# Statistics of the next image cut into thirteen pieces and moved; mode outputs kept in two forms; an inverse transform on four tiles

## The chip, the cores and the metric

One NeuronCore of a Trainium2 chip runs one program. The time is that of the program on the device in microseconds (us), the median of three runs. Every run of this kernel does the same work in the same order.

## The reference, cut to what matters

```python
# x: (8, 256, 256, 64) f32; _gn: group norm over H, W and 2 channels
# layer 0: spectral convolution of the 32x32 lowest modes at either end of the H axis
u_ft = jnp.fft.rfft2(_gn(x), axes=(1, 2))
top = einsum('bxyi,ioxy->bxyo', u_ft[:, :32, :32], w_pos)
bot = einsum('bxyi,ioxy->bxyo', u_ft[:, 224:, :32], w_neg)
x = x + irfft2(out_ft holding top and bot, zero elsewhere)
# layer 1: 3x3 convolution, 64 channels to 64, pad 1
x = x + conv(_gn(x), kernels)
```

The second group norm needs the mean and the variance of x plus layer 0's result. The kernel never sums over those pixels: it takes them from the modes, as weighted sums of products of x's modes with the output's and of squares of the output's, added to sums made of x.

## The kernel before, in words

Three phases follow each other, each a block of five instruction streams (TensorE = PE, VectorE = DVE, ScalarE = ACT, GpSimd = POOL, and SyncE = SP, which issues most DMAs). There is no planner: every engine runs its list in the order written, and semaphores order the engines.

**Phase A** (`phase_a`) reads x once, makes its 64 x 32 modes per image and channel and its sums, and stores the modes (`modes_x`). The change doesn't touch it.

**Phase M** (`phase_m`) multiplies modes by weights. It walks 16 tiles of 4 x 32 modes. Per tile DVE builds the stationary operand `st`: 32 columns per mode, of which columns 0 to 7, 8 to 15 and 16 to 23 hold three forms of the 8 images' modes (L593 to L596: scaled with sign, the halves swapped, and the first one negated) and the rest are zero. PE runs 128 small matmuls per tile, each 32 output partitions wide, on four column tiles in turn (`tq`, L563). ACT copies the result to `ot`, POOL stores three forms to `modes_o` (L621). The weights, 4 MB a transfer, alternate between two buffers; SP and ACT issue them.

**Phase B** (`phase_b`) runs 256 blocks, 32 for each image, 8 output rows each; k is the block, kb its number within the image. One block is, in PE's order: two `y_bank` (transposes of x plus the second step of the inverse transform, L819 and L825), then four `product` (the convolution, 18 matmuls each, fp16 in a high and a low part, L851). Between products 1 and 2 stands whatever else a block carries:

- In 16 blocks of an image a `t_bank` (L799), the first step of the inverse transform: kb 0 to 7 make the second half of this image's rows, kb 19 to 26 (`T_LATER`) the first half of the next one's. One bank is 8 matmuls, each 64 output partitions wide, two column tiles taking turns. The stationary operand is a strided slice of `om`, which holds the output's modes twice, in two forms (`om[:, 0]` and `om[:, 1]`), one per half of the 64 outputs.
- At kb 12 and 13 two `turn_modes` each (four transposes, L770), at kb 17 and 18 the small matmuls of the statistics (`group_sums`, `norm_sums`).

ACT's order in a block is `take_y` twice (L942), `take_m1` (L957), `high` twice (L952), then `t_high` (L933), loads (`load_om`, `load_xm`), `take_modes` (L912, L914), `roots`, `high_weights`. DVE's order is `take(k-1, 2)` (L1136), `sums`, `take(k-1, 3)`, `sums` (L1112, L1113), `low` twice (L1117), `t_low` if there is a t_bank (L1101), `take(k, 1)` (L1131, L1132), and last a piece of the next image's statistics, if this block has one. POOL does `diffs` twice (L1185) and `add_mean` (L1193).

The pieces are eight functions, `terms_rest` to `centre`, due after `take(k, 1)` of kb 14, 15, 16, 17, 18, 19, 28 and 29 (`PIECES_AT`). They turn the mode products into sums, mean, variance, scale factors, and the next image's weights. Within a piece nearly every instruction waits for the one before (`Chain`: each instruction adds to a semaphore and the next one waits for it).

What a product of the next block must have: bank CV + 1 of PSUM emptied by `take(k, 1)`, and both `low` of block k done (`z_lo`):

```python
pe.wait_ge(z_lo, 2 * k + (2 if last_block else 3) + SLOT)   # product 0, L836
pe.wait_ge(out_evac, k * NV + i)                            # product i, L841
```

Of the kernel before, what the change touches and what calls it, by code (L numbers as in the profile page):

```python
# [29 lines left out]
ALU = mybir.AluOpType  # L30
# [28 lines left out]
def constants():  # L59
# [18 lines left out]
    put("eh", np.concatenate([np.cos(a), -np.sin(a)], 0))  # L78
# [13 lines left out]
    put("sgnh", np.where(p < C, 0.5, -0.5))  # L92
# [3 lines left out]
class Chain:  # L96
# [415 lines left out]
def phase_m(nc, w_pos, w_neg, modes_x, modes_o, ps, con, con_in, dev0, room, w_first):  # L512
# [5 lines left out]
    with ExitStack() as ctx:  # L518
# [49 lines left out]
        def _(dve):  # L568
            nc.vector.memset(rstd[:, 5, 0:1], 0.0).then_inc(o_done, KC + GIVEN)
            nc.vector.memset(rstd[:, 5, 1:2], 0.0).then_inc(o_evac, 8)  # L570
            step = Chain(dve, norm_step, 0, 10)
            step(nc.vector.memset(st[:, :, :, 3 * B:], 0.0))
# [11 lines left out]
            step(nc.vector.tensor_scalar(rstd[:, 2, :], rstd[:, 1, :], -1.0, None, ALU.mult))  # L584
            step.end()
            with dve.Fori(0, NM // 2) as t:
                for u in range(2):
# [6 lines left out]
                    nc.vector.tensor_tensor(cols(2), xs[:, u, :, :], scale(2), ALU.mult)  # L594
# [18 lines left out]
        def _(pool):  # L613
# [22 lines left out]
def phase_b(nc, x, out, modes_x, modes_o, ps, con, con_in, ident, ones, halves, taps, w_sq, mean0, dev0, fi_hi, fi_lo):  # L636
# [31 lines left out]
    with ExitStack() as ctx:  # L668
        sb = lambda name, shape, dt=F32: ctx.enter_context(nc.sbuf_tensor(name, shape, dt))
        sem = lambda name: ctx.enter_context(nc.semaphore(name))  # L670
        om = sb("b_om", [P, 2, NKY, C])
# [18 lines left out]
            ("a_rest", "a_ky0", "a_mirror", "a_dc", "part", "dc", "mean", "mean_d", "var", "sd", "sigma",  # L690
             "w1", "w2", "fro", "froot", "f", "sigma_f",
             "rstd0", "rstd1", "inv_f0", "inv_f1", "neg_inv_f0", "neg_inv_f1"))}
        of = lambda name, bn: col[f"{name}{bn % 2}"]
        om_in, xm_in = sem("om_in"), sem("xm_in")
        x_in = [sem(f"bx_in{u}") for u in range(XU)]
        oc_turned, oc_evac = sem("oc_turned"), sem("oc_evac")
        part_ready, group_done, var_ready, sd_ready = map(sem, ("part_ready", "group_done", "b_var_ready", "sd_ready"))
        sig_done, fro_ready, froot_ready = map(sem, ("sig_done", "fro_ready", "froot_ready"))
        mean_ready, mrow_done, om_fixed, next_ready = map(sem, ("mean_ready", "mrow_done", "om_fixed", "next_ready"))
        f_ready, next_wh_ready = sem("f_ready"), sem("next_wh_ready")  # L700
# [12 lines left out]
        STEPS = 36  # L713
# [26 lines left out]
        def _(sync):  # L740
# [6 lines left out]
            sync.wait_ge(om_in, 64)  # L747
# [13 lines left out]
        def _(pe):  # L761
            def turn_modes(bn, q):
                if q == 0:
                    pe.wait_ge(om_in, bn * 64 + 64)
                    pe.wait_ge(t_lo, bn * NTB + GIVEN)
                if q >= 2:
                    pe.wait_ge(oc_evac, bn * NOT + (q - 1))
                for i in range(4):
                    ky = 8 * q + 2 * i
                    last = nc.tensor.transpose(ps[:, S0 + q % 2, i * P:(i + 1) * P],  # L770
                                               om[:, 0, ky:ky + 2, :].rearrange("p y c -> p (y c)"), ident)
                last.then_inc(oc_turned, 1)

            def group_sums(bn):
                pe.wait_ge(part_ready, bn + 1 + GIVEN)
                nc.tensor.matmul(ps[:, S0, 0:1], con("pair_all"), col["part"], start=True, stop=True)
# [9 lines left out]
            def t_bank(bn, hf, q):  # L786
# [80 lines left out]
            for k in range(NBLK):  # L867
# [3 lines left out]
                for i in range(NP):  # L871
                    product(k, i)
                    if i == 1:
                        turn = next_image_at(k, TURN)
                        if turn is not None:
                            for q in range(NOT // 2):
                                turn_modes(b + 1, NOT // 2 * turn + q)
# [14 lines left out]
        def _(act):  # L892
            def load_om(bn, piece):
                form, ri = divmod(piece, 2)
                act.wait_ge(t_done, bn * NTB + GIVEN)
                act.dma_start(om[NKX * ri:NKX * ri + NKX, form, :, :].rearrange("p y o -> p (y o)"),
                              modes_o[form + ri, bn]).then_inc(om_in, 16)
# [19 lines left out]
            def roots(bn):  # L917
                act.wait_ge(var_ready, bn + 1)
                nc.scalar.activation(col["sd"], col["var"], ACT.Sqrt).then_inc(sd_ready, 1)
                act.wait_ge(fro_ready, bn + 1)  # L920
                nc.scalar.activation(col["froot"], col["fro"], ACT.Sqrt).then_inc(froot_ready, 1)

            def high_weights(bn):
                act.wait_ge(f_ready, bn + 1)
                nc.scalar.activation(wh[bn % 2][:, :, :, :], taps[:, :, :, :], ACT.Copy, scale=col["f"]).then_inc(next_wh_ready, 1)

# [32 lines left out]
            for piece in range(4):  # L959
                load_om(0, piece)  # L960
# [4 lines left out]
            roots(0)  # L965
# [7 lines left out]
            for k in range(NBLK):  # L973
# [11 lines left out]
                piece = next_image_at(k, LOAD_OM)  # L985
                if piece is not None:
                    load_om(b + 1, piece)
                turn = next_image_at(k, TURN)
                if turn is not None:
                    for q in range(NOT // 2):  # L990
                        take_modes(b + 1, NOT // 2 * turn + q)
                if next_image_at(k, (ROOTS,)) is not None:
                    roots(b + 1)
# [4 lines left out]
        def _(dve):  # L998
# [4 lines left out]
            def terms_rest(bn, step):  # L1003
# [218 lines left out]
```

## Time and profile before

| | |
|---|---|
| median of three runs | 2946.51 us (2945.62 to 2946.72) |
| the profiled execution | 2947.7 us, of which the span from first to last instruction is 2946.0 us |
| PE busy | 2607.9 us (89%), 30635 matmuls |
| PE weight loads | 2234.9 us (76%) |
| DVE busy | 2529.0 us (86%), 3759 instructions |
| ACT busy | 1608.7 us (55%) |
| POOL busy | 1127.3 us (38%) |
| granted TensorE clock, mean over the span | 0.96 |

The table's shares are means over three phases with different limits, so the rows below go by stretch: a row of the view by windows gives, for one stretch of the span, each engine's busy time in us with its number of instructions, the granted clock (1.00 is 2.4 GHz, 0.50 is 1.2 GHz), the busy share of the DMA engines and the GB/s. In the view by time, a row gives the start and the length in us, engine, line and operation, what it writes and reads, how many equal instructions are merged, and in brackets the idle time of the engine just before and what ended it. One f32 matmul shows as two records.

### The profile page before, as it was taken

The page shows a single profiled execution, that of the slowest core. Times are in us where ns is not written, and L with a number is a line of the kernel's source. Part 1 is how long each engine was busy: PE and PEld are TensorE (multiplying, and loading weights), DVE is VectorE, ACT ScalarE, POOL GpSimd, SP SyncE. Part 2 cuts the span into 40 slices and gives each one's busy share as a digit, 9 for nine tenths or more (in the row PEclk, how much of TensorE's full clock was granted, in tenths as well). Part 3 has the DMA queues.
Part 4 walks back from the last instruction along what each step waited for, and adds up shares of the span by engine and source line. Part 5 has one row for each costly group of instructions (what it writes and reads, how often), then busy time and mean ns, then how long its engine had stood idle before and what let it go on. Part 6 is the DMA issues. An engine that isn't in the chain of part 4 may idle for free.

```text
span 2946.0 us, 74739 instructions
## 1 busy us (share of the span) xinstructions
PE 2607.9 (89%) x30635; PEld 2234.9 (76%) x30635; DVE 2529.0 (86%) x3759; ACT 1608.7 (55%) x2075; POOL 1127.3 (38%) x903
## 2 busy tenths in 40 slices
PE   5999997445489899999989998999999899999999
PEld 1443433344379899899989998998999899989998
DVE  5777775644389999999999999999999999999998
ACT  4677764111256456555556565555556556555654
POOL 3344333212034444434444343444344444434444
PEclk9999999678689999999999999999999999999999
DMA  9999997999627455645645574565547446645553
GB/s 279 331 327 316 302 304 198 312 357 359 159 73 173 111 136 135 165 123 130 173 115 137 130 176 120 126 154 139 136 123 187 115 116 156 154 123 128 138 150 109
DMA packets 1141840, 530.03 MB, mean 180 GB/s; under 512 B 541332, under 2 KB 1131156, under 8 KB 1138452
## 3 DMA queue, kind: packets, MB, share of 16 engines
q1 hardware_dynamic: 1095092, 437.41, 55.6%
q10 hardware_dynamic: 37760, 58.72, 6.8%
q0 software_dynamic: 8672, 29.37, 2.7%
q8 instruction: 237, 3.88, 0.5%
q14 instruction: 79, 0.65, 0.1%
HBM read 370.25 MB, written 155.19 MB: 178 GB/s over the span
## 4 chain that ended last, share of the span: by engine, by line
issue 35%; POOL 22%; DVE 8%; PE 8%; ACT 0%; POOLq 0%; DVEq 0%; ACTq 0%
POOL b_vb L1185 14%; POOL b_m L1193 8%; PE ps L851 6%; DVE b_zl L1117 2%; PE ps L825 1%; PE ps L819 1%; DVE b_ob L1131 1%; DVE b_ob L1136 1%; DVE b_vb L1112 1%; DVE b_xm L1007 1%; DVE b_ob L1132 1%; DVE b_vb L1113 1%; ACT b_zh L952 0%; DVE b_xm L1017 0%; PE ps L799 0%
## 5 line engine op out<-in xcount | busy, mean ns | idle before, releaser
L1185 POOL TENSOR_TENSOR b_vb<-b_yb 128x512 f32<-128x512 f32 x512 | 545.2, 1085 | 1199.2 <-ACT b_yb L942 1080.7
L1117 DVE SCALAR_TENSOR_TENSOR b_zl<-b_vb,b_sc,b_zh 128x1024 f16<-128x1024 f32 x512 | 659.6, 1313 | 62.9 <-ACT b_zh L952 54.6
L851 PE MATMUL ps<-b_wh,b_zh 128*128 128x192 f16 (+2 forms) x6080 | 628.3, 240 | 63.3 <-DVE b_ob L1136 46.3
L952 ACT ACTIVATE b_zh<-b_vb,b_sc 128x1024 f16<-128x1024 f32 x512 | 576.4, 1144 | 189.4 <-DVE b_vb L1113 181.3
L851 PE MATMUL ps<-b_wl,b_zh 128*128 128x192 f16 (+2 forms) x6080 | 624.1, 239 | 0.0
L851 PE MATMUL ps<-b_wh,b_zl 128*128 128x192 f16 (+2 forms) x6080 | 623.8, 239 | 0.0
L851 PEld LDWEIGHTS ps<-b_wh,b_zh 128*128 128x128 f16 x6080 | 493.8, 98 | 120.1 <-DVE b_ob L1136 51.2
L942 ACT ACTIVATE b_yb<-ps 128x512 f32<-128x512 f32 x512 | 305.5, 598 | 494.3 <-PE ps L825 485.8
L851 PEld LDWEIGHTS ps<-b_wl,b_zh 128*128 128x128 f16 x6080 | 499.0, 99 | 24.8
L851 PEld LDWEIGHTS ps<-b_wh,b_zl 128*128 128x128 f16 x6080 | 498.7, 98 | 24.8
L1136 DVE SCALAR_TENSOR_TENSOR b_ob<-ps,b_sc,b_ob 128x512 f32<-128x512 f32 x512 | 382.9, 748 | 22.5 <-PE ps L851 0.5
L1193 POOL TENSOR_TENSOR b_m<-b_m,b_mrow 128x512 f32<-128x512 f32 x256 | 342.0, 1336 | 86.2 <-ACT b_m L957 86.2
L819 PE MATMUL ps<-cst,b_xt 128*128 128x128 f32 x2048 | 318.2, 278 | 11.5 <-issue 7.4
L825 PE MATMUL ps<-fi_hi,b_th 128*128 128x256 f32 x1024 | 308.3, 323 | 0.0
L957 ACT ACTIVATE b_m<-ps,b_sc 128x512 f32<-128x512 f32 x256 | 175.9, 687 | 209.3 <-PE ps L851 181.9
L385 ACT ACTIVATE a_sq<-room 128x2048 f32<-128x2048 f32 x120 | 227.1, 1909 | 86.9 <-DVE a_red L415 35.5
L825 PE MATMUL ps<-fi_lo,b_th 128*128 128x256 f32 x1024 | 264.8, 281 | 0.0
L497 POOL TENSOR_TENSOR a_acc<-a_acc,a_sq 128x2048 f32<-128x2048 f32 x40 | 182.0, 4550 | 211.0 <-ACT a_sq L385 211.0
L337 PE MATMUL ps<-room,cst 128*64 128x512 f32 x1024 | 239.0, 604 | 23.1 <-DMA room<-x 23.1
L819 PEld LDWEIGHTS ps<-cst,b_xt 128*128 128x128 f32 x2048 | 227.9, 142 | 12.2 <-issue 12.2
L1112 DVE TENSOR_TENSOR b_vb<-b_yb,ps 128x256 f32<-128x256 f32 x512 | 210.7, 411 | 3.1 <-ACT b_yb L942 2.8
L1113 DVE TENSOR_TENSOR b_vb<-b_yb,ps 128x256 f32<-128x256 f32 x512 | 212.6, 415 | 0.0
(158 smaller groups left out, 3019.7 us busy)
## 6 DMA issues: line engine op xcount, KB each, us to landing
room<-x SPq DMA_DIRECT2D x256, 512.0 KB, 5.7
b_xt<-x SPq DMA_DIRECT2D x256, 512.0 KB, 6.7
out<-b_ob SPq DMA_DIRECT2D x256, 512.0 KB
b_om<-modes_o ACTq DMA_DIRECT2D x32, 512.0 KB, 6.4
modes_o<-m_o POOLq DMA_DIRECT2D x64, 192.0 KB, 6.3
modes_x<-a_xc POOLq DMA_DIRECT2D x8, 1024.0 KB, 5.9
room<-L_conv_w_pos_r SPq DMA_DIRECT2D x2, 4096.0 KB, 31.1
room<-L_conv_w_pos_i ACTq DMA_DIRECT2D x2, 4096.0 KB, 35.7
```

Of the source, the lines that this page charges most:

```text
L337: last = nc.tensor.matmul(ps[64 * g:64 * g + 64, n % 2, :], fw[:, j, :], xt[:, n % NX, 8 * g:8 * g + 8, C * j:C * j + C], start=(j == 0), ...
L819: nc.tensor.matmul(ps[:, bank, k * W + jj * P:k * W + (jj + 1) * P], xt[:, m % XU, j, r:r + 2, :].rearrange("p r c -> p (r c)"), ident, is ...
L825: last = nc.tensor.matmul(ps[:, bank, k * W:(k + 1) * W], th[:, r:r + 2, :].rearrange("p r c -> p (r c)"), f[:, :], start=False, stop=(f i ...
L851: last = nc.tensor.matmul(ps[:, CV + i, (row + q0) * C:(row + q1) * C], z[:, pair % RING, part, :], w[:, part, q0:q1, :].rearrange("p q o ...
L942: nc.scalar.activation(yb[:, g % 2, :, 1:1 + W], ps[:, Y0 + g % 2, :].rearrange("p (k w) -> p k w", k=2), ACT.Copy).then_inc(y_evac, 1)
L952: nc.scalar.activation(z_slot(zh, g), v_slot(g), ACT.Copy, scale=of("rstd", g // NY)).then_inc(z_hi, 1)
L1112: v.tensor_tensor(vb[:, g % 4, :, 2, :], even, odd, ALU.add)
L1113: v.tensor_tensor(vb[:, g % 4, :, 3, :], even, odd, ALU.subtract).then_inc(v_sum, 1)
L1117: v.scalar_tensor_tensor(z_slot(zl, g), v_slot(g), of("rstd", g // NY), z_slot(zh, g), ALU.mult, ALU.subtract).then_inc(z_lo, 1)
L1136: v.scalar_tensor_tensor(side, bank, scale, side, ALU.mult, ALU.add).then_inc(out_evac, 1)
L1185: nc.gpsimd.tensor_tensor(vb[:, g % 4, :, 0:2, :], cols[:, :, :, 0:PH], cols[:, :, :, 1:1 + PH], ALU.subtract)\
L1193: nc.gpsimd.tensor_tensor(rows, rows, mrow[k // NB % 2][:, :].unsqueeze(1).broadcast_to([P, RB, C]), ALU.add)\
```

## The change

- The pieces of the statistics become thirteen, at kb 9 to 14, 16, 17, 19 and 28 to 31, and stand after `sums` and before `low` instead of after `take(k, 1)`. A piece waits only where it needs a result (`start`, `settle`).
- `terms_rest` and `sum_rest` (two passes over 1984 elements per partition) become `cross(0)` to `cross(3)`, one pass over 448 or 512 elements each. The squares of the output's modes are summed by ACT in `take_modes`, five `Square` activations per image that write in place to PSUM; `turn_modes` and `take_modes` go one by one at kb 8 to 11 and wait for these squares. The eleven partial sums are weighted and added in one instruction.
- ACT scales the centre weights (`wc`) in `high_weights`, now at kb 29; DVE did so in `centre`.
- Phase M makes, multiplies and stores two forms instead of three; `om` holds one form for each of two images in turn, so its loads are 2 of 512 KB per image instead of 4, at kb 2 and 3 instead of 8 to 11. `xm` is loaded at kb 0 and 5 instead of 4 and 6.
- `t_bank` has 16 matmuls, 32 output partitions wide, on four column tiles, with a second copy of the cosine and sine table in the constants, instead of 8 matmuls 64 wide. First-half banks stand at kb 20 to 27.

```diff
-        LOAD_XM, LOAD_OM, TURN = (4, 6), (8, 9, 10, 11), (12, 13)
-        GROUP, NORMS, ROOTS, HIGH_W = 17, 18, 19, 27
-        PIECES_AT = (14, 15, 16, 17, 18, 19, 28, 29)
-        T_LATER = 19
+        LOAD_XM, LOAD_OM, TURN = (0, 5), (2, 3), (8, 9, 10, 11)
+        GROUP, NORMS, ROOT_SD, ROOT_FRO, HIGH_W = 15, 18, 18, 20, 29
+        PIECES_AT = (9, 10, 11, 12, 13, 14, 16, 17, 19, 28, 29, 30, 31)
+        T_LATER = 20
...
# phase M
-                    nc.vector.tensor_tensor(cols(2), xs[:, u, :, :], scale(2), ALU.mult)
...
-                    pool.dma_start(o_v[n, tq], ot[32 * tq:32 * tq + 3 * B, u, :, :]).then_inc(o_stored[u], 16)
+                    pool.dma_start(o_v[n, tq], ot[32 * tq:32 * tq + 2 * B, u, :, :]).then_inc(o_stored[u], 16)
...
# PE, t_bank
-                        last = nc.tensor.matmul(ps[64 * half:64 * half + 64, S0 + t_slot(bn, hf, q), i * HH:(i + 1) * HH],
-                                                om[:, :, :, c].rearrange("p f y -> p (f y)"), con("eh")[:, hf * HH:(hf + 1) * HH],
-                                                start=True, stop=True)
+                        for f in range(2):
+                            lo = 64 * half + 32 * f
+                            last = nc.tensor.matmul(ps[lo:lo + NKY, S0 + t_slot(bn, hf, q), i * HH:(i + 1) * HH],
+                                                    om[bn % 2][:, :, c], eh[:, f, hf * HH:(hf + 1) * HH],
+                                                    start=True, stop=True)
...
# ACT, end of take_modes
+                act.wait_ge(oc_evac, bn * NOT + (q + 1))
+                acc = terms[:, bn % 2, q:q + 1]
+                if q == 0:
+                    rest = ps[0:C, S0, P:]
+                    nc.scalar.activation(rest, rest, ACT.Square, accum_out=acc[0:C])
+                    low, acc = ps[C:P, S0, :], acc[C:P]
+                else:
+                    low = ps[:, S0 + q % 2, :]
+                nc.scalar.activation(low, low, ACT.Square, accum_out=acc).then_inc(squares_done, 1)
...
# ACT, end of high_weights
+                for r in range(2):
+                    half = slice(C * r, C * r + C)
+                    last = nc.scalar.activation(wc[half, :, :], taps[half, 2:4, 1 + r, :], ACT.Copy, scale=col["f"][half])
+                last.then_inc(wc_made, 1)
...
# DVE
+            def cross(q):
+                def piece(bn, step):
+                    acc = terms[:, bn % 2, 4 + q:5 + q]
+                    ky = slice(8 * q + (q == 0), 8 * q + 8)
+                    dve.wait_ge(oc_evac, bn * NOT + (q + 1))
+                    if q == 0:
+                        dve.wait_ge(xm_in, bn * 32 + 32)
+                    step.start(v.scalar_tensor_tensor(xm[:, :, ky], xm[:, :, ky], 1.0, oc[:, :, ky], ALU.mult, ALU.mult, accum_out=acc))
+                return piece
...
+            def whole_part(bn, step):
+                acc = terms[:, bn % 2, :]
+                step.settle()
+                step(v.scalar_tensor_tensor(xm[:, :, 0], xm[:, :, 0], 1.0, oc[:, :, 0], ALU.mult, ALU.mult, accum_out=acc[:, 8:9]))
+                dve.wait_ge(squares_done, bn * NOT + NOT)
+                step(v.scalar_tensor_tensor(xm[:, 0, 0:11], acc[:, :], 1.0, con("part_weights"), ALU.mult, ALU.mult,
+                                            accum_out=col["part"]))
                 v.memset(sc[:, 47:48], 0.0).then_inc(part_ready, 1)
...
# DVE, the loop over blocks
                 for g in new[1:]:
                     sums(g)
+                piece = next_image_at(k, PIECES_AT)
+                if piece is not None:
+                    pieces[piece](b + 1, step)
                 for g in new:
                     low(g)
                 if t_bank_at(k):
                     t_low(*t_bank_at(k))
                 take(k, 1)
-                piece = next_image_at(k, PIECES_AT)
-                if piece is not None:
-                    pieces[piece](b + 1, step)
```

The other new pieces are `column0` (five instructions on 1 to 64 elements), `moments` (4), `variance` (3), `fix_modes` (3), `scales` (5), `scales_rest` (6), `weights` (one pass over 1024 elements and one over 128) and `centre` (two copies and two differences of 128 elements on 64 partitions).

## Rows read from the trace of the kernel before

**Rows 1.** View by windows: phase M (columns as in the section on the profile).

```profile
519.00:775.00 256.00, 122.36 (x4096) 114.28 (x4096) 133.71 (x77) 39.86 (x66) 53.10 (x82) 0.77 0.94 314
```

**Rows 2.** View by windows from one L1131 to a later one (columns PE, PEld, DVE, ACT, POOL).

```profile
1187.96:1195.11 7.15, 7.15 (x91) 6.84 (x89) 6.61 (x11) 3.96 (x5) 3.32 (x3) 1.00 0.76 191
1140.41:1148.79 8.38, 8.38 (x106) 7.88 (x105) 8.10 (x12) 5.12 (x7) 3.34 (x3) 1.00 0.47 114
1292.16:1300.36 8.20, 8.20 (x106) 7.71 (x104) 8.00 (x13) 5.07 (x8) 3.35 (x3) 1.00 0.44 108
1209.47:1225.61 16.14, 16.14 (x199) 15.47 (x196) 13.42 (x22) 12.50 (x22) 6.63 (x6) 1.00 0.58 145
1225.61:1283.96 58.35, 51.77 (x600) 48.33 (x598) 56.83 (x106) 28.63 (x38) 24.53 (x19) 0.97 0.44 111
1347.37:1366.06 18.69, 15.71 (x175) 14.50 (x173) 18.25 (x33) 8.36 (x10) 7.82 (x6) 0.91 0.42 108
1115.55:1381.97 266.42, 255.53 (x3075) 240.83 (x3074) 254.38 (x405) 154.94 (x211) 111.32 (x96) 0.99 0.56 140
```

**Rows 3.** View by time, one block without extra work, 1188 to 1196 us.

```profile
1188.62 0.74 DVE L1132 SCALAR_TENSOR_TENSOR b_ob<-ps,b_sc,b_m 128x512 f32<-128x512 f32 x1
...
1190.67 0.61 PE L851 MATMUL ps<-b_wh,b_zh 128*128 128x192 f16 x6
...
1191.63 1.28 POOL L1193 TENSOR_TENSOR b_m<-b_m,b_mrow 128x512 f32<-128x512 f32 x1 [0.30 <-ACT b_m L957]
...
1192.63 2.56 DVE L1117 SCALAR_TENSOR_TENSOR b_zl<-b_vb,b_sc,b_zh 128x1024 f16<-128x1024 f32 x2 [0.44 <-ACT b_zh L952]
...
1195.79 0.60 ACT L942 ACTIVATE b_yb<-ps 128x512 f32<-128x512 f32 x1 [2.16 <-PE ps L825]
```

**Rows 4.** View by time, DVE, the first image's statistics: POOL is idle.

```profile
797.56 2.23 DVE L1010 SCALAR_TENSOR_TENSOR b_xm<-b_xm,b_oc 128x1984 f32<-128x1984 f32 x1
...
799.83 0.27 DVE L1014 SCALAR_TENSOR_TENSOR b_xm<-b_xm,b_oc 128x64 f32<-128x64 f32 x1
...
802.88 0.16 DVE L1029 TENSOR_SCALAR b_sc<-ps 128x1 f32<-128x1 f32 x1 [1.11 <-PE ps L777]
...
809.84 1.28 DVE L1074 SCALAR_TENSOR_TENSOR b_wl<-taps,b_sc,b_wh 128x1024 f16<-128x1024 f32 x1 [1.22 <-ACT b_wh L925]
```

**Rows 5.** View by time, the second image's L1007 and POOL beside it.

```profile
1226.96 4.02 POOL L1185 TENSOR_TENSOR b_vb<-b_yb 128x512 f32<-128x512 f32 x2 [3.55 <-ACT b_yb L942]
...
1227.11 2.98 DVE L1007 SCALAR_TENSOR_TENSOR b_xm<-b_xm,b_oc 128x1984 f32<-128x1984 f32 x1
```

**Rows 6.** View by time, PE: one t_bank, and a run of phase M's matmuls.

```profile
1119.07 1.18 PE L799 MATMUL ps<-cst,b_om 128*64 128x128 f32 x16
...
623.15 5.50 PE L563 MATMUL ps<-m_w,m_s 128*32 128x64 f32 x187 [3.04 <-DMA m_w<-L_conv_w_pos_i]
```

**Rows 7.** View by windows: within that run of phase M.

```profile
622.00:627.00 5.00, 3.85 (x140) 3.86 (x144) 4.99 (x3) 0.65 (x2) 2.29 (x4) 1.00 1.06 289
```

**Rows 8.** View by time, ACT: take_modes at kb 12, and the table load before phase M's root.

```profile
1215.95 0.77 ACT L912 ACTIVATE b_oc<-ps 64x256 f32<-64x256 f32 x2
1216.73 0.80 ACT L914 ACTIVATE b_oc<-ps 64x256 f32<-64x256 f32 x2
...
519.92 1.28 ACT L602 ACT_TABLE_LOAD   x1 [8.52 <-PEq L240]
```

**Rows 9.** The page's costliest groups: phase A's squares on ACT.

```profile
L385 ACT ACTIVATE a_sq<-room 128x2048 f32<-128x2048 f32 x120 | 227.1, 1909 | 86.9 <-DVE a_red L415 35.5
```

**Rows 10.** View by line (busy us, mean ns, idle before): phase M's third form, t_bank's records.

```profile
L594 DVE TENSOR_TENSOR m_s<-m_x,m_rstd 128x1024 f32<-128x1024 f32 x16 | 33.9, 2121 | 0.0
...
L799 PE MATMUL ps<-cst,b_om 128*64 128x128 f32 x2048 | 150.9, 291 | 3.6 <-DVE b_th L1101 1.6 <-DVE b_sc L1050 1.3
```

**Rows 11.** View by time: phase M's wait for weights, and phase B's first take_modes.

```profile
597.75 5.56 PE L563 MATMUL ps<-room,m_s 128*32 128x64 f32 x192 [15.74 <-DMA room<-L_conv_w_pos_i]
...
788.78 0.77 ACT L912 ACTIVATE b_oc<-ps 64x256 f32<-64x256 f32 x2 [24.26 <-PE ps L770]
```

More of the change, by code:

```diff
@@ L670, in phase_b @@
         sem = lambda name: ctx.enter_context(nc.semaphore(name))
-        om = sb("b_om", [P, 2, NKY, C])
+        om = [sb(f"b_om{i}", [P, NKY, C]) for i in range(2)]
         xm = sb("b_xm", [P, NKX, NKY])
@@ L875, in _ @@
                         if turn is not None:
-                            for q in range(NOT // 2):
-                                turn_modes(b + 1, NOT // 2 * turn + q)
+                            turn_modes(b + 1, turn)
                         if next_image_at(k, (GROUP,)) is not None:
@@ L892, in _, with load_om @@
         def _(act):
[L893 to L897, printed above, removed]
+            def load_om(bn, ri):
+                if bn >= 2:
+                    act.wait_ge(t_done, (bn - 1) * NTB + GIVEN)
+                act.dma_start(om[bn % 2][NKX * ri:NKX * ri + NKX, :, :].rearrange("p y o -> p (y o)"),
+                              modes_o[ri, bn]).then_inc(om_in, 16)
             def load_xm(bn, piece):
@@ L957, in take_m1 @@
                 nc.scalar.activation(m1[:, :], ps[:, CV, :], ACT.Copy, scale=of("inv_f", k // NB)).then_inc(m1_evac, 1)
-            for piece in range(4):
-                load_om(0, piece)
+            for ri in range(2):
+                load_om(0, ri)
             for piece in range(2):
@@ L984, in _ @@
                     load_xm(b + 1, piece)
-                piece = next_image_at(k, LOAD_OM)
-                if piece is not None:
-                    load_om(b + 1, piece)
+                ri = next_image_at(k, LOAD_OM)
+                if ri is not None:
+                    load_om(b + 1, ri)
                 turn = next_image_at(k, TURN)
                 if turn is not None:
[L990 to L993, printed above, removed]
+                    take_modes(b + 1, turn)
+                if next_image_at(k, (ROOT_SD,)) is not None:
+                    root_sd(b + 1)
+                if next_image_at(k, (ROOT_FRO,)) is not None:
+                    root_fro(b + 1)
                 if next_image_at(k, (HIGH_W,)) is not None:
@@ new lines, in column0 @@
+            def column0(bn, step):
+                acc = terms[:, bn % 2, :]
+                step.settle()
+                step.start(v.tensor_tensor(col["dc"], oc[:, 0, 0:1], xm[:, 0, 0:1], ALU.add))
+                step.start(v.tensor_tensor(acc[:, 10:11], oc[:, 0, 0:1], oc[:, 0, 0:1], ALU.mult))
+                step.start(v.scalar_tensor_tensor(xm[:, 1:32, 1], oc[:, 1:32, 0], 2.0, oc[:, 63:32:-1, 0],
+                                                  ALU.mult, ALU.mult, accum_out=acc[:, 9:10]))
+                step.settle()
+                step.start(v.scalar_tensor_tensor(xm[:, :, 0], xm[:, :, 0], 4.0, oc[:, :, 0], ALU.mult, ALU.add))
@@ L1136, in take @@
                     v.scalar_tensor_tensor(side, bank, scale, side, ALU.mult, ALU.add).then_inc(out_evac, 1)
-            pieces = (terms_rest, sum_rest, sum_ky0, moments, fix_modes, scales, weights, centre)
+            pieces = (cross(0), cross(1), cross(2), cross(3), column0, whole_part, moments, variance, fix_modes,
+                      scales, scales_rest, weights, centre)
             v.memset(sc[:, 46:47], 0.0).then_inc(y_done, YG)
```

147 lines of the change are left out of this document (72 added, 75 removed).

## The prediction

> **What bounds the kernel now.** I went first to the view by windows, by phase: phase M is 256 us with its DMA engines 94% busy [rows 1], and the 256 blocks after it are the rest of the time behind phase A, which the change leaves alone. Then I cut one image into blocks by DVE's first instruction of `take(k, 1)` (L1131), and asked of each kind of block which engine is full [rows 2]. A block without extra work lasts 7.15 us and PE is busy all 7.15 of it, DVE 6.61: PE is the bound. A block with a t_bank lasts 8.38 us where PE leads (PE 8.38, DVE 8.10); where DVE is behind it comes down to 8.20, and that is what DVE needs with no wait for others: 8.00 busy and 0.20 of handshakes with itself. Two blocks with two turn_modes each last 16.14, so one turn costs PE (16.14 - 14.30)/4 = 0.46. The third look is where blocks are longer than PE asks: the six behind the pieces of kb 14 to 19 last 58.35 us, of which DVE is busy 56.83 and PE only 51.77; PE's need would be 4 x 7.15 + 2 x 8.38 = 45.4. The two behind the pieces of kb 28 and 29 last 18.69 against 14.30. That is 13.0 + 4.4 = 17.4 us an image in which DVE's statistics are the bound; about 1.4 of it comes back, since blocks in which DVE catches up run below PE's 8.38 and 7.15.
>
> So PE's own need of an image is 16 x 7.15 + 16 x 8.38 + 4 x 0.46 = 250.3, 250.5 with the few small statistics matmuls, against a period of 266.42. **No more than 15.9 us an image can be gained without touching PE, and only in seven images** (the eighth has no next one).
>
> **What a late DVE costs.** DVE may be late without PE noticing. In the plain block `take(k, 1)` ends at 1188.62 + 0.74 = 1189.36 and the product that needs its bank starts at 1190.67 [rows 3]: 1.31 us to spare. And in each plain block DVE regains 7.15 - 6.61 - 0.20 = 0.35 (taken as 0.36), in one with a turn 0.80, in a t_bank block 0.18. So I carry a lag from block to block: add the piece, take off what is regained, and what is over 1.31 stalls PE. A piece inside the 0.44 us in which DVE waits for ACT before `low` [rows 3] is within that regained time, not on top of it. Before, pieces of 2 to 4 us stood in six blocks running, and each overran.
>
> **The new pieces.** DVE needs 2.23 us for 1984 elements, 0.27 for 64, 0.16 for one [rows 4], so 1.05 ns an element. cross(0), 448 elements, is 0.63 and 0.04 for reading the sum, 0.67; the other three 0.73. column0: five instructions, 0.85 with two waits on itself; whole_part 0.8; moments 0.6; variance 0.55; fix_modes 0.65; scales 0.8; scales_rest 0.9; weights 1.28 [rows 4] + 0.37; centre 1.2. These small ones are estimates from 0.16 an instruction and some 0.04 a wait. Together 11.9 us against 17.4 and the part hidden before. In a block in which DVE is on time, POOL's add_mean runs to 1191.63 + 1.28 = 1192.91 [rows 3], and a piece would start at 1192.19 (1192.63 - 0.44); L1007 shows what that does: POOL's two instructions and DVE's pass, begun 0.15 us apart, took 4.02 together and DVE 2.98 instead of 2.23 [rows 4, 5]. So I add up to 0.5 to a piece that comes with no lag, less where DVE is late already and POOL is done.
>
> The lag after each block, in us: kb 9 0.40, 10 0.46, 11 0.46, 12 0.90, 13 1.31 (stall 0.1), 14 1.31 (0.4), 15 0.55 (PE's group_sums lengthen this block), 16 0.79, 17 0.98, 18 0.22, 19 0.82; the eight t_bank blocks take it to 0; kb 28 0.97, 29 1.31 (0.2), 30 1.31 (1.3, the 1.65 of weights), 31 1.31 (0.8). Stalls: 2.9. I take 4.5, because POOL may also meet a late piece. Lower bound 0, upper: 0.75 (2.98 - 2.23) on each of thirteen pieces, some 9.8 of which about 7 isn't absorbed, 11.5 in all.
>
> **ACT's part.** A turn's take_modes is 0.77 + 0.80 [rows 8]; phase A's Square takes 1.91 for 2048 elements [rows 9], so one of 512 is about 0.6, with the read of its sum 0.7. 2.3 to 2.4 us a turn, 3.0 for the first, which squares in two parts. ACT is idle 2.16 us before take_y [rows 3], 2.6 in a block that the turn lengthens, and DVE reads that copy only after `take(k-1, 2)`, some 0.9 later. Covered; without the cover it would be 0.4 in one block an image. high_weights with the two scalings is 1.7 and fits the same 2.16. The loads of om and xm are fewer and move to blocks in which ACT issues nothing else; nothing waits behind them.
>
> **The t_bank.** Before, 16 records in 1.18 us, two column tiles in turn [rows 6]; less one record's own 0.29 [rows 10] that is 0.89 over seven starts of a pair, 127 ns a pair with the first one's slow start in it. After, 32 records on four tiles. Phase M runs four tiles of 32: 5.50 us for 192 records (187 recorded), less 0.29 by 191 is 27 ns, so 109 ns a group of four, at a granted clock of 1.00 [rows 6, 7]. If a group with 128 moving columns takes that, or a pair's time, eight groups cost what eight pairs cost: 0. Lower bound, eight times 127 - 109: -0.14 a bank. Upper bound: phase M's groups have half the moving columns, and if their time were four streams sharing the room of two, a group of t_bank would take 218 and a bank 8 x 0.11 = 0.9 more. I take 0: a pair of 64 weight columns and a group of four of 32 both bring 128 weight columns, and both take 109 to 127 ns, so the weights are the likelier cause.
>
> **Phase M and the way into phase B.** The third form goes: 16 x 2.1 us of DVE [rows 10], and a third of the bytes that POOL stores, 64 x 64 KB = 4.2 MB. PE waits for weights 15.74 us in such a tile [rows 11], so DVE's part shows little: two of its passes before the first matmul, 3 to 4 us. The bytes stand in a phase with DMA 94% busy at 314 GB/s [rows 1]: 13 us if all were on the path. I take 8 for both, bounds 2 and 15. Into phase B, ACT waits 24.26 us up to the first take_modes [rows 11], 12 of them for loads of 3 MB, now 2: 3 off. The squares add 3 on ACT, but DVE's two long passes (2 x 2.23) go between the turns, and its weights are shorter by 1: 3 off. Together 6, bounds 2 and 9.
>
> **Sum.** An image 250.5 + 4.5 = 255.0, 11.4 less; seven are 80. With 14 in front: 94. From the profiled execution's 2947.7 that gives 2854, and 2853 on the median, which stands 1.2 below it.
>
> **Rivals.**
>
> (a) *POOL's turn.* The pieces move from behind `take(k, 1)`, where POOL begins its diffs, to a place where add_mean runs. If each loses 0.75 to POOL, an image takes 250.5 + 11.5 = 262.0, seven gain 31, and the time is 2947 - 45 = 2902, or 2890 if half of the pieces do. For it: the row of L1007. Against it: a late DVE finds POOL done. The Trainium skill, page "VectorE: DVE Perf Modes", section "Two Vector instructions with no wait between them", says that an instruction with two SBUF inputs reads one "through the second SBUF read interface, shared with GpSimd". L1007 has two such inputs, and its row agrees; cross, column0 and weights have them too.
>
> (b) *ACT's tables.* Rows show one table load of 1.28 us on ACT, before phase M's Sqrt [rows 8], after a phase of Square. Here Square and Sqrt take turns in each image. If they don't share a table, two loads an image go into ACT's 2.16, and the one at kb 8 stands on top of 3.0: 1 to 2 us an image, so 2853 + 12 = 2865. The Trainium skill, "ScalarE: Activation LUTs", section "Table sets: the hidden batching unit", asks to batch by set and lists no Square beside Sqrt; by its 2.66 us a switch ACT would spend 43 us more in eight images. Which functions share a set no row shows.
>
> (c) *Four tiles at the price of two pairs*, the one that ends slower. With 0.9 more a bank, PE's need is 250.3 + 14.4, an image 269.4, 3.0 over the old period; seven are 21, the last image's eight banks 7, the first eight 7, less 14: 2968. It decides from about 0.73 a bank, where 128 banks eat the 94. For it: phase M's groups take 110 ns at both clocks though at 1.00 their 64 columns need half of that. Against it: the equal weight columns, as above.
>
> (d) *Nothing on the path.* If PE were the bound throughout, all this would be 0 to 15 us. The 58.35 against 45.4 speaks against it.
>
> **Chances.** Main case 0.62, its own range 2828 to 2880; (a) 0.17; (b) 0.10; (c) 0.08; (d) 0.03. Time 2853. Range 2826 to 2897: below is all stalls gone in most images with the high end in phase M, above (a). This kernel's measurement tells a change from none at 0.2%, 5.9 us: faster 0.90, the same 0.03, slower 0.07.
>
> **What would show it.** Right: image period near 255; plain blocks at 7.15 with a piece in them; L1131 to L1131 above 8 us only at t_banks and kb 29 to 31; a t_bank of 32 records in 1.1 to 1.2 us; phase M near 248. Wrong: t_bank blocks over 8.6 (c); pieces with rows 0.5 to 1 us above the lengths given here and periods of 7.6 to 8.5 at kb 9 to 19 (a); table loads in phase B (b). An ACT that ends take_modes so late that take_y waits would prove the cover false.

## The result, and the profile after

The changed kernel takes 2874.36 us (median of 4 runs, 2873.82 to 2875.38) against 2946.61 for the kernel before beside it: a ratio of 0.9753 [0.9741, 0.9765]. 2853 was forecast; the time is inside the range, 21 us above the forecast. But the two large parts of the sum, the blocks and what lies ahead of them, came out far from what was written, in opposite directions. By stages, read from the profiled executions ("A" ends where SP issues the first transfer of weights; "change-over" is from there to the start of phase M; "blocks" is from the first to the last `take(k, 1)`; the last column is the best version, found by the experiments below):

| us | before | after | difference | after, 224 bytes ahead of `room` |
|---|---|---|---|---|
| phase A | 476.5 | 498.1 | +21.6 | 475.0 |
| change-over | 42.8 | 46.4 | +3.6 | 41.9 |
| phase M | 255.8 | 272.2 | +16.4 | 247.1 |
| way into phase B | 72.2 | 62.5 | -9.7 | 62.4 |
| blocks | 2092.0 | 1986.4 | -105.6 | 1981.7 |
| span | 2946.0 | 2872.2 | -73.8 | 2814.7 |

The blocks gain 106 where 80 were forecast. What lies ahead of them loses 32 where 14 were to be gained, and 21.6 of that in phase A, which does the same work in both kernels.

**The blocks.** The view by windows from one `take(k, 1)` (now L1171) to a later one, as in [rows 2]: the second image, a plain block with a piece in it (kb 13), a block with one turn and a piece (kb 12), and a t_bank block.

```profile
1132.14:1383.66 251.52, 250.69 (x3330) 236.74 (x3328) 245.70 (x399) 160.38 (x223) 109.01 (x97) 1.00 0.64 144
1227.60:1234.76 7.16, 7.16 (x90) 6.85 (x89) 7.02 (x17) 4.18 (x5) 3.31 (x3) 1.00 0.94 194
1219.97:1227.60 7.63, 7.63 (x94) 7.32 (x93) 7.53 (x13) 4.11 (x6) 3.32 (x3) 1.00 0.40 98
1303.51:1311.88 8.37, 8.37 (x123) 7.85 (x122) 8.15 (x12) 5.22 (x7) 3.44 (x3) 1.00 0.61 144
```

An image takes 251.52 instead of 266.42, and PE is busy for 250.69 of it. The plain block has a piece and still lasts 7.16, PE's own need; so does the block with a turn (7.15 + 0.46 = 7.61). Two of the last blocks of an image are over it, 8.20 at kb 30 and 7.77 at kb 31 in the mean of six images. On the page DVE's share of the chain that ended last fell from 8% to 2%.

**The t_bank** costs nearly the same on four tiles, 0.05 us less: by time and by line, against 1.18 us [rows 6] and 150.9 us in all [rows 10].

```profile
1315.53 1.13 PE L808 MATMUL ps<-cst,b_om 128*32 128x128 f32 x32
...
L808 PE MATMUL ps<-cst,b_om 128*32 128x128 f32 x4096 | 144.6, 283 | 0.7 <-DVE b_sc L1087 0.7
```

**Phase A.** The view of the DMA queues from 20 to 470 us, in phase A in both kernels. The row GB/s gives 40 equal slices, that of q1, SP's queue, its packets, MB, and the time that they took as a share of 16 engines, and the last the median us from issue to landing. Before:

```profile
GB/s 347 343 341 344 338 343 317 337 333 325 331 336 347 347 347 217 358 335 346 325 181 362 337 344 330 191 349 334 346 331 220 268 332 344 336 305 232 334 273 0
...
q1 hardware_dynamic: 264140, 133.17, 98.8%
...
room<-x SPq DMA_DIRECT2D x252, 512.0 KB, 5.7
```

And after:

```profile
GB/s 291 291 290 290 291 291 291 290 290 291 287 313 301 290 290 290 290 323 290 290 290 290 323 290 290 290 290 309 305 290 290 290 290 323 290 290 290 290 323 290
...
q1 hardware_dynamic: 250806, 126.45, 112.0%
...
room<-x SPq DMA_DIRECT2D x241, 512.0 KB, 7.2
```

Before, the loads of x run at some 340 GB/s and stop now and then, when `room` has no free place. After, they never stop, at 290. The same loads have become slower: in the same 450 us fewer bytes took more of the DMA engines' time, and the loads are now the bound of the phase. Who waits for them is in the page's costliest groups, first PE's matmuls before, then PE's and ACT's after, where [rows 9] has ACT waiting for DVE:

```profile
L337 PE MATMUL ps<-room,cst 128*64 128x512 f32 x1024 | 239.0, 604 | 23.1 <-DMA room<-x 23.1
...
L344 PE MATMUL ps<-room,cst 128*64 128x512 f32 x1024 | 241.7, 605 | 56.6 <-DMA room<-x 54.7
L392 ACT ACTIVATE a_sq<-room 128x2048 f32<-128x2048 f32 x120 | 227.0, 1908 | 111.1 <-DMA room<-x 70.6
```

The engines work as long as before (Square 1908 ns, 1909 before), but PE is idle for 56.6 us ahead of these matmuls, 23.1 before, and ACT for 111.1 instead of 86.9.

**Phase M** is 16 us longer though it stores a third less. The view by windows, in answer to [rows 1]: DVE's busy time is down from 133.71 to 102.92 as forecast, the DMA engines are as full as before (0.97, and 0.94 in [rows 1]), but at 280 GB/s instead of 314.

```profile
544.00:816.00 272.00, 121.67 (x4096) 114.39 (x4096) 102.92 (x60) 39.89 (x66) 48.22 (x82) 0.75 0.97 280
```

### The profile page after: what moved, and what is told of

Same layout as the page of the kernel before. It is cut to its first block, busy times and chain, and to the rows that moved or that the text cites. A ratio compares the mean times of both kernels' runs of the same rounds, so it can differ in the third digit from the quotient of the medians.

```text
span 2872.2 us, 78866 instructions
## 1 busy us (share of the span) xinstructions
PE 2576.3 (90%) x32683; PEld 2204.6 (77%) x32683; DVE 2431.6 (85%) x3694; ACT 1651.9 (58%) x2171; POOL 1107.6 (39%) x903
## 4 chain that ended last, share of the span: by engine, by line
issue 36%; POOL 26%; PE 8%; DVE 2%; POOLq 0%; DVEq 0%; ACT 0%; ACTq 0%
POOL b_vb L1226 16%; POOL b_m L1234 10%; PE ps L860 6%; PE ps L834 1%; PE ps L828 1%; DVE b_zl L1157 0%; PE ps L808 0%; POOLq L1224 0%; DVE b_vb L1152 0%; DVE b_ob L1176 0%; DVE b_ob L1171 0%; DVE b_th L1141 0%; DVE b_ob L1172 0%; DVE b_vb L1153 0%; DVE b_wl L1116 0%
## 5 line engine op out<-in xcount | busy, mean ns | idle before, releaser
L1226 POOL TENSOR_TENSOR b_vb<-b_yb 128x512 f32<-128x512 f32 x512 | 529.1, 1054 | 1104.7 <-ACT b_yb L968 1104.7
L978 ACT ACTIVATE b_zh<-b_vb,b_sc 128x1024 f16<-128x1024 f32 x512 | 586.7, 1162 | 45.3 <-DVE b_vb L1153 28.2
L344 PE MATMUL ps<-room,cst 128*64 128x512 f32 x1024 | 241.7, 605 | 56.6 <-DMA room<-x 54.7
L392 ACT ACTIVATE a_sq<-room 128x2048 f32<-128x2048 f32 x120 | 227.0, 1908 | 111.1 <-DMA room<-x 70.6
L344 PEld LDWEIGHTS ps<-room,cst 128*64 128x64 f32 x1024 | 66.0, 137 | 204.1 <-issue 131.0
L1152 DVE TENSOR_TENSOR b_vb<-b_yb,ps 128x256 f32<-128x256 f32 x512 | 211.1, 412 | 3.7 <-ACT b_yb L968 2.9
## 6 DMA issues: line engine op xcount, KB each, us to landing
room<-L_conv_w_pos_i ACTq DMA_DIRECT2D x2, 4096.0 KB, 38.5
m_w<-L_conv_w_pos_i ACTq DMA_DIRECT2D x2, 4096.0 KB, 42.3
```

What stands on the lines that cost most here:

```text
L344: last = nc.tensor.matmul(ps[64 * g:64 * g + 64, n % 2, :], fw[:, j, :], xt[:, n % NX, 8 * g:8 * g + 8, C * j:C * j + C], start=(j == 0), ...
L392: nc.scalar.activation(to, xt[:, n % NX, :, :].rearrange("p r e -> p (r e)"), ACT.Square).then_inc(sq_done, 1)
L978: nc.scalar.activation(z_slot(zh, g), v_slot(g), ACT.Copy, scale=of("rstd", g // NY)).then_inc(z_hi, 1)
L1152: v.tensor_tensor(vb[:, g % 4, :, 2, :], even, odd, ALU.add)
L1226: nc.gpsimd.tensor_tensor(vb[:, g % 4, :, 0:2, :], cols[:, :, :, 0:PH], cols[:, :, :, 1:1 + PH], ALU.subtract)\
```

## The experiments

**Where `room` begins.** The change gives the constants more columns: 6664 bytes per partition become 7728, and every tile that is laid behind them moves. `room`, which takes all of x in phase A and every other tile of weights in phase M, began at byte 30464 of a partition, 119 x 256; now it begins at 31520, 1056 bytes further on and 32 past 123 x 256. The second cosine and sine table, 1024 bytes, would by this count alone have left it on a multiple of 256; the other 32 come with the eleven columns of `part_weights`, where one column stood. No run has only one of the two. Six kernels differ from one of the two by an unused tile ahead of `room` and by nothing else:

```diff
         fi_lo = sb("fi_lo", [P, W], F32R)
+        sb("gap", [P, 56])      # 224 bytes; 8: 32 bytes, 24: 96 bytes
```

In the kernel before it stands in the same place, with 8, 16 or 64 columns. What was expected:

> The changed kernel with 32 unused bytes per partition after fi_lo, so that room, m_w and b_xt start on multiples of 64 bytes again, as in the kernel before; in the changed kernel the larger table of constants put them 32 bytes off. Theory A (a DMA that lands off a multiple of 64 bytes in SBUF takes longer per packet): phase A back from 498 to about 477 us, phase M about 20 shorter, blocks as in the changed kernel (image 251.5), total 2826 to 2834. Rival H (the DMAs are slower for a reason that SBUF addresses don't touch: where x and the modes lie in HBM, the size of the constants, the chip): 2872 to 2876, phase A 498.

> The kernel before with the same 32 bytes, which put room, m_w and b_xt 32 bytes off. Theory A: phase A 476 to about 498, phase M about 20 longer, total 2985 to 2995, though nothing of the change is in it. Rival H: 2945 to 2948.

> The kernel before with 64 bytes: every tile moves, but stays on a multiple of 64 (no longer of 256). Theory A with a step of 64: 2945 to 2948. If the step is 128 or 256 bytes: phase A longer, total 2955 to 2995. Rival H: 2945 to 2948.

> The changed kernel with 224 unused bytes: room, m_w and b_xt start on multiples of 256 bytes, as in the kernel before. Every layout tried so far that leaves those multiples has phase A at 498 us instead of 477, whichever kernel. Theory A256 (what counts is a multiple of 256): phase A 476 to 478, phase M 245 to 256, total 2822 to 2835. Rival U (the layout of before is fast for another reason, and any other is slow): 2870 to 2876.

> The changed kernel with 96 bytes: the three tiles on a multiple of 128, not of 256. If the step is 128: as f1, 2822 to 2835. If it is 256: 2870 to 2876, phase A 498. Rival U: 2870 to 2876.

> The kernel before with 256 bytes: all tiles moved, the three still on multiples of 256. Theory A256: 2945 to 2949. Rival U: 2995 to 3005, phase A 498.

| kernel and gap | `room` at a multiple of | time, us (ratio to before) | phase A | phase M |
|---|---|---|---|---|
| before | 256 | 2946 | 476.5 | 255.8 |
| before, 32 bytes | 32 | 3003.5 (1.0185 [1.0168, 1.0202]) | 497.7 | 279.4 |
| before, 64 | 64 | 2998.9 (1.0177 [1.0160, 1.0194]) | 498.0 | 276.6 |
| before, 256 | 256 | 2945.9 (1.0001 [0.9991, 1.0010]) | 474.9 | 256.9 |
| after | 32 | 2874.4 (0.9753 [0.9741, 0.9765]) | 498.1 | 272.2 |
| after, 32 | 64 | 2872.5 (0.9745 [0.9729, 0.9761]) | 498.4 | 271.3 |
| after, 96 | 128 | 2864.6 (0.9724 [0.9708, 0.9740]) | 496.8 | 266.3 |
| after, 224 | 256 | 2817.3 (0.9568 [0.9552, 0.9584]) | 475.0 | 247.1 |

The first theory, a step of 64 bytes, fell with 32 bytes more in the changed kernel and with 64 in the kernel before: neither is fast. Multiples of 256 are, in both kernels and, of the places tried, only they; 128 gives back 10 us, most of it in phase M. 32 unused bytes cost the kernel before 57 us, and 224 bring the changed one 57. A part of this is in the blocks, whose loads move too: they take 9.5 us longer in the kernel before with 32 bytes, 4.1 with 64, and 4.7 less in the changed one with 224. The expectations left that out, and these three times lie 4 to 9 us outside what was expected. **That is the version that beats both: 2817.25 us** (2816.43 to 2819.92). From its page:

```profile
L345 PE MATMUL ps<-room,cst 128*64 128x512 f32 x1024 | 239.3, 605 | 22.5 <-DMA room<-x 22.5
...
room<-x SPq DMA_DIRECT2D x256, 512.0 KB, 5.7
room<-L_conv_w_pos_r SPq DMA_DIRECT2D x2, 4096.0 KB, 29.4
room<-L_conv_w_pos_i ACTq DMA_DIRECT2D x2, 4096.0 KB, 34.6
m_w<-L_conv_w_pos_r SPq DMA_DIRECT2D x2, 4096.0 KB, 32.4
m_w<-L_conv_w_pos_i ACTq DMA_DIRECT2D x2, 4096.0 KB, 36.7
```

and the same of the changed kernel without the gap:

```profile
room<-L_conv_w_pos_r SPq DMA_DIRECT2D x2, 4096.0 KB, 33.7
room<-L_conv_w_pos_i ACTq DMA_DIRECT2D x2, 4096.0 KB, 38.5
m_w<-L_conv_w_pos_r SPq DMA_DIRECT2D x2, 4096.0 KB, 37.5
m_w<-L_conv_w_pos_i ACTq DMA_DIRECT2D x2, 4096.0 KB, 42.3
```

The load of x in the kernel before with 32 unused bytes:

```profile
room<-x SPq DMA_DIRECT2D x256, 512.0 KB, 7.2
```

The Trainium skill, page "DMA: Bandwidth & Descriptors", section "How a descriptor splits into AXI transactions", says that a transaction reads at most 256 bytes and "must start from a 256B-aligned address". By that rule, as an estimate, a piece of 512 bytes is two transactions where it begins on a multiple of 256 and three where it doesn't, whether off by 32, 64 or 128. x goes into `room` in pieces of two pixels of 64 channels, 512 bytes, and the traces agree: a load takes 7.2 us at all three, 5.7 or 5.8 on a multiple. The page speaks of reads; here the place that is written to was moved, and no trace counts transactions. So that the address decides is shown, and why it does is not.

**Is it the DMA's target, or the tiles that engines use?** One kernel keeps `room` on its multiple and moves the rest by 32 bytes: phase A's tiles that only engines write, and phase M's second buffer of weights `m_w` with all behind it.

```diff
+        sb("a_gap", [P, 8])
         sq = sb("a_sq", [P, 3, RC * 2 * C])
...
+        sb("m_gap", [P, 8])
         wt_rest = sb("m_w", [P, C, 2 * MC])
```

> The changed kernel with 224 bytes ahead of `room`, and 32 bytes more behind it: ahead of phase A's tiles that only engines write (`a_sq` on) and ahead of phase M's `m_w`. `room`, which takes all of x in phase A and every other tile of weights in phase M, stands on a multiple of 256 bytes; all else of these two phases doesn't. Theory (the place that a DMA writes to counts): phase A ends at 475, phase M is between 247 and 272, about 260, the time about 2830. Rival (the tiles that the engines read and write count): phase A ends at 498, phase M is 266 to 272, the time 2862 to 2866.

2839.63 us (2839.12 to 2841.81; 0.9638 [0.9624, 0.9651]). Phase A ends at 475.1: there the engines' tiles don't matter, the target of the loads does. Phase M takes 268.0, not the 260 expected. Its transfers follow each its own target, those to `room` close to the rows of the aligned kernel, those to `m_w` as without any gap:

```profile
room<-L_conv_w_pos_r SPq DMA_DIRECT2D x2, 4096.0 KB, 30.1
room<-L_conv_w_pos_i ACTq DMA_DIRECT2D x2, 4096.0 KB, 35.9
m_w<-L_conv_w_pos_r SPq DMA_DIRECT2D x2, 4096.0 KB, 36.8
m_w<-L_conv_w_pos_i ACTq DMA_DIRECT2D x2, 4096.0 KB, 42.3
```

Per pair of tiles that is 5.6 + 1.3 = 6.9 of the 9.5 us more (38.5 - 34.6 + 42.3 - 36.7) that both together cost, where I had put one half. That leaves some of phase M's 21 us open: `m_x`, `m_s` and `m_o` moved too, and PE ran at a granted clock of 0.73, against 0.80 with all on multiples, as these windows show, first of this kernel and then of the one with 224 bytes:

```profile
517.10:785.10 268.00, 122.38 (x4096) 114.46 (x4096) 104.03 (x60) 39.80 (x66) 48.22 (x82) 0.73 0.97 284
```

```profile
516.90:764.00 247.10, 122.06 (x4096) 114.14 (x4096) 103.97 (x60) 39.82 (x66) 48.22 (x82) 0.80 0.94 308
```

**Size or place of the pieces?** First the thirteen pieces, nine of them (kb 9 to 19) put back behind `take(k, 1)`, with 32 bytes ahead of `room`; then the old eight pieces put ahead of `low`, one block later each.

```diff
-                if piece is not None:
+                if piece is not None and piece > 8:
                     pieces[piece](b + 1, step)
...
                 take(k, 1)
+                if piece is not None and piece <= 8:
+                    pieces[piece](b + 1, step)
```

> As e1, but the nine pieces of kb 9 to 19 stand behind take(k, 1) again; 28 to 31 stay before low. Theory L (a late DVE is absorbed up to 1.3 us and regained in the next blocks; size and spacing of the pieces count, not the place): image 251.5 to 252.5, total 0 to 7 us over e1. Rival W (the place in the 0.44 us wait is what hides them): the nine pieces, some 7 us by the rows of the changed kernel, stand on the path: 25 to 50 us over e1.

```diff
-        PIECES_AT = (14, 15, 16, 17, 18, 19, 28, 29)
+        PIECES_AT = (15, 16, 17, 18, 19, 20, 29, 30)
...
+                piece = next_image_at(k, PIECES_AT)
+                if piece is not None:
+                    pieces[piece](b + 1, step)
                 for g in new:
                     low(g)
...
                 take(k, 1)
-                piece = next_image_at(k, PIECES_AT)
-                if piece is not None:
-                    pieces[piece](b + 1, step)
```

> The kernel before, its layout too, with its eight pieces of 1.3 to 4 us moved alone: before low of the next block instead of behind take(k, 1). Theory L (size and spacing count, not the place): each piece loses the 0.18 us self-wait that it filled and nothing else, 0 to 3 us an image, total 2945 to 2968. Rival W (the place in DVE's wait hides 0.44 of each): 8 x 0.44 less an image, 25 us over seven images, total 2915 to 2930.

The first takes 2878.71 us (0.9768 [0.9752, 0.9785]), 6.3 over the same kernel with its pieces ahead of `low`; an image takes 252.28 against 251.62. The second takes 2963.71 (1.0068 [1.0051, 1.0085]), 18 more than the kernel before beside it; in the mean of six an image takes 269.1 instead of 266.5. This is not the price of the place alone: the results come a block later, and the matmuls that take them stay at kb 17 to 19. PE's waits for them, by line, first before:

```profile
L776 PE MATMUL ps<-b_sc,cst 128*128 128x1 f32 x16 | 3.4, 283 | 21.0 <-DVE b_sc L1024 21.0
```

and with the pieces moved:

```profile
L776 PE MATMUL ps<-b_sc,cst 128*128 128x1 f32 x16 | 4.6, 357 | 31.1 <-DVE b_sc L1024 31.1
```

With those of `norm_sums` (9.0 to 12.1) and of the t_banks (3.6 to 12.8) PE's waits for the statistics grow by 22 us, while the waits ahead of the convolution's matmuls fall from 63.3 to 45.3. What the place costs large pieces is therefore open. To small pieces it is worth 6 us, so nearly all of the gain in the blocks is left to the smaller work and its spacing; no run separates these two.

**The third form of phase M**, put back at equal alignment.

```diff
+            step(nc.vector.tensor_scalar(rstd[:, 2, :], rstd[:, 1, :], -1.0, None, ALU.mult))
...
+                    nc.vector.tensor_tensor(cols(2), xs[:, u, :, :], scale(2), ALU.mult)
...
-                    pool.dma_start(o_v[n, tq], ot[32 * tq:32 * tq + 2 * B, u, :, :]).then_inc(o_stored[u], 16)
+                    pool.dma_start(o_v[n, tq], ot[32 * tq:32 * tq + 3 * B, u, :, :]).then_inc(o_stored[u], 16)
```

> The changed kernel with 224 bytes ahead of `room` (2817.3), and the third form put back into phase M: made by DVE (one more pass of 2.1 us a tile), multiplied in the zero columns that are there anyway, stored (4.2 MB more). Theory: at equal alignment the form is worth what the prediction said, 8 us, all of it in phase M: 247.1 there becomes about 255 to 256 (the kernel before has 255.8), the time 2825 to 2827. Rival: phase M is bound by the weights' transfers and hides the form, and the 8.7 us by which phase M is shorter come from elsewhere: 2817 to 2819.

2828.47 us (2827.68 to 2831.21; 0.9599 [0.9586, 0.9612]). Phase M takes 255.7, so the form is worth 8.6 there; the blocks are the same (1982.5). The median is 11.2 above the kernel without the form and 1.5 above the range expected: 1.8 of it stands in phase A of the profiled execution (476.8), which the edit doesn't touch.

**How late may DVE be?** One more instruction of 1024 elements, at kb 24 or at kb 30 of seven images, with 224 bytes ahead of `room`.

```diff
+                if k % NB == 24 and k // NB + 1 < B:      # 30 in the other
+                    v.tensor_reduce(spare[:, :], taps[:, :, :, :].rearrange("p a q o -> p a (q o)"), AX.X, ALU.add)
                 for g in new:
                     low(g)
```

> The changed kernel with 224 bytes ahead of `room`, and one more DVE instruction of 1024 elements (about 1.1 us, of no use) ahead of `low` at kb 24 of seven images. Theory of the lag: DVE may be 1.31 us late and regains 0.18 in each t_bank block; at kb 24 it is about on time, so the 1.1 are absorbed but for 0.4 to 0.5 still there at kb 28: 0 to 0.5 an image, 2817 to 2821. Rival (DVE is the bound wherever it has an added instruction): 1.1 an image, 2825.

> The same instruction at kb 30 instead, where DVE is already as late as PE lets it be. Theory of the lag: all 1.1 us are on the path, seven times: 7.5 to 8, so 2825. Rival (PE is the bound throughout and DVE's work is free): 2817.

The same 1.2 us cost 0.50 an image at kb 24 (251.52 against 251.02; 2822.42 us, 0.9576 [0.9563, 0.9589]) and 1.93 at kb 30 (252.95; 2833.34 us, 0.9615 [0.9602, 0.9628], where 2825 was expected). The first size is the theory's 0.4 to 0.5, though the median is 1.4 above the range named; phases A and M of the profiled execution are 4.7 longer, untouched. Its trace has the lag: against the kernel without the instruction `take(24, 1)` comes 0.9 us later and `take(27, 1)` 0.5 to 0.6, while ACT's copies of PE's y_banks come no later at all up to kb 27 and 0.15 later at kb 28. The second size is more than the instruction itself. By time, DVE, POOL and PE at kb 30 of the second image with the instruction:

```profile
1315.26 1.21 DVE L1214 TENSOR_REDUCE b_spare<-taps 128x4 f32<-128x1024 f32 x1
1316.39 3.27 DVE L1159 SCALAR_TENSOR_TENSOR b_zl<-b_vb,b_sc,b_zh 128x1024 f16<-128x1024 f32 x2
...
1317.54 3.02 POOL L1230 TENSOR_TENSOR b_vb<-b_yb 128x512 f32<-128x512 f32 x2 [3.54 <-ACT b_yb L970]
...
1321.04 0.59 PE L862 MATMUL ps<-b_wh,b_zh 128*128 128x192 f16 x5 [1.90 <-DVE b_ob L1174]
```

and without it:

```profile
1310.86 2.47 DVE L1158 SCALAR_TENSOR_TENSOR b_zl<-b_vb,b_sc,b_zh 128x1024 f16<-128x1024 f32 x2
...
1313.14 2.08 POOL L1227 TENSOR_TENSOR b_vb<-b_yb 128x512 f32<-128x512 f32 x2 [3.55 <-ACT b_yb L969]
```

`low` moves back until POOL's `diffs` of the next block run beside it, and takes 3.27 instead of 2.47, POOL 3.02 instead of 2.08. These 0.8 and the 1.2 of the instruction, which runs on into `low` by 0.08, are the 1.93. Both of `low`'s tensor inputs are in SBUF. The Trainium skill, page "VectorE: DVE Perf Modes", section "Two Vector instructions with no wait between them", has such an instruction read one of them through an interface that it shares with GpSimd; these rows agree.

## Why the prediction was right and wrong

The forecast was 94 us of gain; 72 came. This is two errors against each other, and that the time lies inside the range is in part luck: with `room` on its multiple it would have been 2817, below the range. At equal alignment the change is worth 2945.47 - 2817.25 = 128 us; 57 of them go to where `room` and the tiles behind it begin. Putting `room` and phase B's tiles alone on multiples brings back 35 of these (2874.36 - 2839.63).

- **"phase A, which the change leaves alone"** is the step that failed, and with it "With 14 in front". No instruction of phase A is changed, but its tiles are laid behind the constants, and these grew. The sum has no term for the 1064 bytes by which they grew and which push `room`. In place of -14 stand +32: +21.6 and +3.6 in phase A and the change-over, +16.4 in phase M, -9.7 on the way into phase B.
- **Phase M, -8**, was right at equal alignment: 247.1 against 255.8, and 8.6 back with the form.
- **Way into phase B, -6**, was too small by 4. ACT's wait for the first `take_modes` fell from 24.26 [rows 11] to 18.20, 6 where 3 were put down to the loads; the squares follow at 0.46 and 0.57 with 0.20 each for the read of the sum. By time:

```profile
824.94 0.77 ACT L920 ACTIVATE b_oc<-ps 64x256 f32<-64x256 f32 x2 [18.20 <-PE ps L776]
...
826.53 0.46 ACT L929 ACTIVATE ps<-ps 64x384 f32<-64x384 f32 x1
827.00 0.20 ACT L929 ACTIVATION_READ_ACCUMULATOR ps<-ps 64x1 f32 x1
827.21 0.57 ACT L933 ACTIVATE ps<-ps 64x512 f32<-64x512 f32 x1
827.80 0.20 ACT L933 ACTIVATION_READ_ACCUMULATOR ps<-ps 64x1 f32 x1
```

- **PE's own need, 250.5**, was right: 250.69 busy. It is the bound of an image now.
- **Stalls, "I take 4.5"**, is the term that was too large: the image is 251.53, about 1.0 over the need, and seven times 3.5 is 24 of the 26 us by which the blocks gained more. By block, 1.6 was lost at kb 28 to 31 (2.3 forecast) and 0.9 at kb 8 to 19 (0.5 forecast), but the t_bank blocks of kb 0 to 7, at 8.21 to 8.29 instead of 8.38, gave 1.3 back, for which the need had no term. The 1.6 laid on top for POOL was not needed.
- **The lag** (1.31 to spare, 0.18 regained in a t_bank block) held in the main where it was tried: 1.2 us at kb 24 cost 0.50, and kb 25 to 27 regained 0.3 to 0.5 where three times 0.18 is 0.54. At the limit it lacked a term, the 0.8 that `low` loses to POOL.
- **t_bank 0** was right, 1.13 against 1.18, and rival (c) fell with it: the t_bank blocks take 8.21 to 8.55, under the 8.6 that would have shown it.
- **Rival (a)** had the right price and the wrong effect. The pieces do meet `add_mean`: by time, and then by line, the passes over 512 elements take 1.09 on the mean for the 0.73 worked out.

```profile
1208.18 1.29 POOL L1234 TENSOR_TENSOR b_m<-b_m,b_mrow 128x512 f32<-128x512 f32 x1 [0.30 <-ACT b_m L983]
...
1208.87 1.14 DVE L1039 SCALAR_TENSOR_TENSOR b_xm<-b_xm,b_oc 128x512 f32<-128x512 f32 x1
...
L1039 DVE SCALAR_TENSOR_TENSOR b_xm<-b_xm,b_oc 128x512 f32<-128x512 f32 x24 | 26.2, 1093 | 5.6 <-ACT b_oc L922 5.6
```

  But the blocks of kb 10 to 12 last 7.61 to 7.63, as long as PE needs: the lag takes the 0.4 in. "A late DVE finds POOL done" is true of `add_mean` alone; a later one meets the next `diffs`.
- **ACT's cover** failed by the prediction's own sign at one place, and it cost PE nothing. Behind the first turn, in each of the seven images, `take_modes` ends when take_y is due:

```profile
1197.93 0.20 ACT L933 ACTIVATION_READ_ACCUMULATOR ps<-ps 64x1 f32 x1
1198.15 1.09 ACT L968 ACTIVATE b_yb<-ps 128x512 f32<-128x512 f32 x2
```

  DVE's `sums` come 0.13 us later for it, and `low` behind them meets `diffs` and takes 3.26. So kb 9 lasts 8.33 behind a kb 8 of 6.68, against the sign that only t_banks and kb 29 to 31 go above 8; PE shows no idle time there.
- **Rival (b)** is refuted: by line, the only table loads stand in phases A and M, none in phase B, where Square and Sqrt take turns in every image. No order by table sets was needed for this pair.

```profile
L392 ACT ACT_TABLE_LOAD x1 | 1.3, 1283 | 16.2 <-PEq L150 16.2
L607 ACT ACT_TABLE_LOAD x1 | 1.3, 1283 | 11.4 <-PEq L247 11.4
```

- **Rival (d)**, nothing on the path, fell with the 106 us of the blocks.
- **Slips in the working** changed nothing: the thirteen pieces as listed add up to 10.9 us, not 11.9, and the stalls to 2.8, not 2.9; half the price of (a) would give 258.5 an image and about 2878, not 2890; and the t_bank's upper bound, 218 against the pair's 127, is 0.7 a bank, not 0.9.

## What to carry to other kernels

A change that makes any tile larger moves all that are laid behind it, so look at where the targets of the large DMAs begin, in phases that the diff doesn't name too; here 224 unused bytes were worth as much as half of what was won by rearranging VectorE. Cut work for an engine that is almost full into pieces no longer than it may be late, with blocks between them to catch up: smaller work and its spacing brought nearly all of the gain here, the exact place 6 us. Once PE is busy for 250.7 of 251.5 us, such work ends: only less work for PE shortens the image further.

## What was not expected of the hardware

- Loads of 512 KB into `room` landed 5.7 to 5.8 us after issue where it began on a multiple of 256 bytes, and 7.2 us at 32, 64 or 128 bytes off; the rate in phase A fell from some 340 to 290 GB/s. The kernel before became 2% slower by 32 or 64 unused bytes, though the engines' instructions that read `room` took as long as before.
- In phase M 128 bytes off is better than 32 (266.3 against 272.2), in phase A it isn't (496.8 against 498.1). Why was not settled.
- Four column tiles of 32 with 128 moving columns take 1.13 us for 32 records, as long as two of 64 take for 16.
